# Routed experts of a float32 attention and feed-forward layer: blocks of 128 rows of one expert each become blocks of four 32-row parts, each part with an expert of its own

## The diff under test

Each expert's rows are rounded up to 32 instead of 128. A block is still 128 gathered rows, but consists of four parts of 32 rows, and each part has its own expert; the worst case needs 20 blocks (80 parts). A part's matmuls have a stationary operand of 32 columns and write 32 PSUM partitions of their own. The first part reads its weights in place, through the register as before; the weights of the other three are copied into one of two sets of buffers, two parts' inner weights (128x1024) by ScalarE, one part's by VectorE, and the three parts' third matrices (128x512) by VectorE. The bias row selector is spread over 128 columns by GpSimd for each block. The output product is cut into two halves of 256 columns.

```diff
-NB = (TOP * T - NE) // P + NE
-CONSTS = 15
-BLOCKS_MAX = 32
+PARTS = 4
+ROWS = P // PARTS
+NB = -(-((TOP * T - NE) // ROWS + NE) // PARTS)
+NQ = NB * PARTS
+COPY_ACT = (1, 2)
+COPY_DVE = (3,)
+CONSTS = 13
+BLOCKS_MAX = NB
...
+        homes = ((39, 52, 58), (80, 88, 94))
+        part_w = [[None] + [at(first * KB, f"part_w{i}{x}", [P, 2, C, P]) for x, first in enumerate(homes[i], 1)] for i in range(2)]
+        part_w3 = [[None] + [at((first + 4) * KB, f"part_w3{i}{x}", [P, E]) for x, first in enumerate(homes[i], 1)] for i in range(2)]
+        ended = at(56 * KB, "ended", [P, NQ, NE])
+        row_hot = at(108 * KB, "row_hot", [P, 2, P], F32R)
...
-                dst = bank[2 + i % 2][:, 0:2 * P]
-                w = res[:, bass.ds(e, 1), 0:2 * C * P].rearrange("p o (a c n) -> p (o a) c n", a=2, c=C)
+                pe.wait_ge(w_copied_act, len(COPY_ACT) * (i + 1))
+                if COPY_DVE:
+                    pe.wait_ge(w_copied_dve, len(COPY_DVE) * (i + 1))
+                own = res[:, bass.ds(e, 1), 0:2 * C * P].rearrange("p o (a c n) -> p (o a) c n", a=2, c=C)
                 for c in range(C):
-                    pe.matmul(dst.rearrange("p (a n) -> p a n", a=2), turned_x[:, i % 2, c, :], w[:, :, c, :],
-                              start=c == 0, stop=False)
-                pe.matmul(dst, expert_hot[:, i:i + 1].to_broadcast([P, P]), b12[:, :], start=False,
-                          stop=True).then_inc(rt_inner, 1)
+                    for x in range(PARTS):
+                        w = own if x == 0 else part_w[i % 2][x]
+                        pe.matmul(bank[2 + i % 2][part(x), 0:2 * P].rearrange("p (a n) -> p a n", a=2),
+                                  turned_x[:, i % 2, c, part(x)], w[:, :, c, :], start=c == 0, stop=False)
+                pe.wait_ge(rows_hot, i + 1)
+                pe.matmul(bank[2 + i % 2][:, 0:2 * P], row_hot[:, i % 2, :], b12[:, :], start=False, stop=True).then_inc(rt_inner, 1)
...
-                pe.matmul(bank[6 + i % 2][:, :], routed_ht[:, i % 2, :],
-                          res[:, bass.ds(e, 1), 2 * C * P:2 * C * P + E].rearrange("p o n -> p (o n)"),
-                          start=True, stop=True).then_inc(rt_out, 1)
+                pe.wait_ge(w3_copied, i + 1)
+                own = res[:, bass.ds(e, 1), 2 * C * P:RES].rearrange("p o n -> p (o n)")
+                for n in range(2):
+                    cols = slice(n * E // 2, (n + 1) * E // 2)
+                    for x in range(PARTS):
+                        w3_part = own if x == 0 else part_w3[i % 2][x]
+                        ins = pe.matmul(bank[6 + i % 2][part(x), cols], routed_ht[:, i % 2, part(x)], w3_part[:, cols],
+                                        start=True, stop=True)
+                ins.then_inc(rt_out, 1)
...
-                e = pe.value_load(expert_i[0:1, i:i + 1], min_val=0, max_val=NE - 1)
+                e = pe.value_load(expert_i[0:1, i * PARTS:i * PARTS + 1], min_val=0, max_val=NE - 1)
...
+            def routed_weights(i):
+                if i == 0:
+                    act.wait_ge(experts_ready, 1)
+                    act.wait_ge(res_loaded, NE * 32)
+                    act.wait_ge(h2_ready, 4)
+                    act.wait_ge(tokens_found, 1)
+                if i == 1:
+                    act.wait_ge(y_ready, B)
+                if i >= 2:
+                    act.wait_ge(rt_inner, i - 1)
+                for x in COPY_ACT:
+                    n = i * PARTS + x
+                    e = act.value_load(expert_i[0:1, n:n + 1], min_val=0, max_val=NE - 1)
+                    nc.scalar.copy(part_w[i % 2][x][:, :, :, :].rearrange("p a c n -> p (a c n)"),
+                                   res[:, bass.ds(e, 1), 0:2 * C * P].rearrange("p o n -> p (o n)")).then_inc(w_copied_act, 1)
+            routed_weights(0)
             routed_copy(0)
             for i in range(NB):
                 if i + 1 < NB:
                     routed_copy(i + 1)
+                    routed_weights(i + 1)
...
+            def spread_hot(i):
+                if i == 0:
+                    pool.wait_ge(experts_ready, 1)
+                if i >= 2:
+                    pool.wait_ge(rt_inner, i - 1)
+                nc.gpsimd.tensor_copy(row_hot[:, i % 2, :].rearrange("p (x n) -> p x n", x=PARTS),
+                                    expert_hot[:, i * PARTS:(i + 1) * PARTS].unsqueeze(2).to_broadcast([P, PARTS, ROWS])
+                                    ).then_inc(rows_hot, 1)
             pool.wait_ge(tokens_ready, 1)
             pool.wait_ge(h2_ready, 4)
-            for i in range(NB):
+            for i in range(XBUF):
+                fetch_rows(i)
+            for i in range(2):
+                spread_hot(i)
+            for i in range(XBUF, NB):
                 fetch_rows(i)
                 if i >= XBUF + 3:
                     send_rows(i - XBUF - 3)
+                spread_hot(i - XBUF + 2)
             for i in range(NB - XBUF - 3, NB):
+                if i + 5 < NB:
+                    spread_hot(i + 5)
...
-            link(nc.vector.tensor_tensor(over_e[:, :, :], counts[:, B, :].unsqueeze(2).to_broadcast([P, NE, B]),
-                                         tile_starts[:, :].unsqueeze(1).to_broadcast([P, NE, B]), ALU.is_gt))
-            link(nc.vector.reduce_sum(blocks_e[:, :], over_e[:, :, :], AX_X))
+            link(nc.vector.tensor_scalar(blocks_e[:, :], counts[:, B, :], 0.5 * (ROWS - 1), 1.0 / ROWS, ALU.add, ALU.mult))
+            link(nc.vector.tensor_scalar(blocks_e[:, :], blocks_e[:, :], ROUND, None, ALU.add))
+            link(nc.vector.tensor_scalar(blocks_e[:, :], blocks_e[:, :], ROUND, None, ALU.subtract))
             link(nc.vector.tensor_tensor(sums_e[:, :, :], blocks_e[:, :].unsqueeze(1).to_broadcast([P, NE, NE]), earlier_e[:, :, :],
                                          ALU.mult))
             link(nc.vector.reduce_sum(first_e[:, :], sums_e[:, :, :], AX_X))
             link(nc.vector.scalar_tensor_tensor(out=r2[:, :, :], in0=first_e[:, :].unsqueeze(1).to_broadcast([P, B, NE]),
-                                                scalar=float(P), in1=counts[:, 0:B, :], op0=ALU.mult, op1=ALU.add))
+                                                scalar=float(ROWS), in1=counts[:, 0:B, :], op0=ALU.mult, op1=ALU.add))
...
-            ended = block_hot[:, :, :].rearrange("p n i -> p (n i)")[:, 0:NB * NE].rearrange("p (i e) -> p i e", e=NE)
-            link(nc.vector.tensor_tensor(ended, end_e[:, :].unsqueeze(1).to_broadcast([P, NB, NE]),
-                                         block_no[:, 0:NB].unsqueeze(2).to_broadcast([P, NB, NE]), ALU.is_le))
-            link(nc.vector.reduce_sum(expert_f[:, 0:NB], ended, AX_X))
-            link(nc.vector.tensor_scalar(expert_f[:, 0:NB], expert_f[:, 0:NB], float(NE - 1), None, ALU.min))
-            link(nc.vector.tensor_copy(expert_i[:, 0:NB], expert_f[:, 0:NB]))
-            nc.vector.tensor_scalar(expert_hot[:, 0:NB], expert_f[:, 0:NB], own_row[:, :], None,
+            link(nc.vector.tensor_tensor(ended[:, :, :], end_e[:, :].unsqueeze(1).to_broadcast([P, NQ, NE]),
+                                         part_no[:, 0:NQ].unsqueeze(2).to_broadcast([P, NQ, NE]), ALU.is_le))
+            link(nc.vector.reduce_sum(expert_f[:, 0:NQ], ended[:, :, :], AX_X))
+            link(nc.vector.tensor_scalar(expert_f[:, 0:NQ], expert_f[:, 0:NQ], float(NE - 1), None, ALU.min))
+            link(nc.vector.tensor_copy(expert_i[:, 0:NQ], expert_f[:, 0:NQ]))
+            nc.vector.tensor_scalar(expert_hot[:, 0:NQ], expert_f[:, 0:NQ], own_row[:, :], None,
                                     ALU.is_equal).then_inc(experts_ready, 1)
...
+            def routed_weights(i):
+                if not COPY_DVE:
+                    return
+                if i == 0:
+                    dve.wait_ge(res_loaded, NE * 32)
+                    dve.wait_ge(h2_ready, 4)
+                if i == 1:
+                    dve.wait_ge(y_ready, B)
+                if i >= 2:
+                    dve.wait_ge(rt_inner, i - 1)
+                for x in COPY_DVE:
+                    n = i * PARTS + x
+                    e = dve.value_load(expert_i[0:1, n:n + 1], min_val=0, max_val=NE - 1)
+                    nc.vector.tensor_copy(part_w[i % 2][x][:, :, :, :].rearrange("p a c n -> p (a c n)"),
+                                          res[:, bass.ds(e, 1), 0:2 * C * P].rearrange("p o n -> p (o n)")).then_inc(w_copied_dve, 1)
+            def routed_w3(i):
+                if i == 0:
+                    dve.wait_ge(experts_ready, 1)
+                    dve.wait_ge(res_loaded, NE * 32)
+                if i == 1:
+                    dve.wait_ge(y_ready, B)
+                if i >= 2:
+                    dve.wait_ge(rt_out, i - 1)
+                for x in range(1, PARTS):
+                    n = i * PARTS + x
+                    e = dve.value_load(expert_i[0:1, n:n + 1], min_val=0, max_val=NE - 1)
```

(30 more changed lines are left out.)

## The program it belongs to

```python
    def _L0_ffn_ref(x, router_w, router_b, router_bias, ew1, eb1, ew2, eb2, ew3, eb3, sw1, sb1, sw2, sb2, sw3, sb3):
        ...
        _, idx = jax.lax.top_k(masked, K)
        vals = (jnp.take_along_axis(scores, idx, axis=1) * SCALE).astype(x.dtype)
        gate = jnp.zeros((T, E), x.dtype).at[jnp.arange(T)[:, None], idx].add(vals)

        def step(y, p):
            w1, b1, w2, b2, w3, b3, ge = p
            h = jax.nn.silu(xt @ w1 + b1) * (xt @ w2 + b2)
            return (y + ge[:, None] * (h @ w3 + b3), None)
        y, _ = jax.lax.scan(step, jnp.zeros_like(xt), (ew1, eb1, ew2, eb2, ew3, eb3, gate.T))
        z = jax.nn.silu(xt @ sw1 + sb1) * (xt @ sw2 + sb2) @ sw3 + sb3
        return (y + z).reshape(shape)
    x = x + _L0_xattn_ref(_layernorm(x, axis=-1), ctx_4096, ctx_4096, pos_BxS2, mask_BxSxS2_ik0, L0_xattn_Wq, L0_xattn_Wk, L0_xattn_Wv, L0_xattn_Wo)
    x = x + _L0_ffn_ref(_layernorm(x, axis=-1), L0_ffn_router_w, L0_ffn_router_b, L0_ffn_router_bias, L0_ffn_ew1, L0_ffn_eb1, L0_ffn_ew2, L0_ffn_eb2, L0_ffn_ew3, L0_ffn_eb3, L0_ffn_sw1, L0_ffn_sb1, L0_ffn_sw2, L0_ffn_sb2, L0_ffn_sw3, L0_ffn_sb3)
    return x
```

## The kernel as it stood

| | |
|---|---|
| median time of three runs | 813.33 us (813.2 to 814.99) |
| profiled execution: its time, its span | 814.11 us, 812.3 us |
| TensorE matmul busy | 748.7 us, 92% |
| TensorE weight load busy (beside the matmuls) | 619.2 us, 76% |
| VectorE busy | 592.5 us, 73% |
| ScalarE busy | 299.7 us, 37% |
| GpSimd busy | 312.1 us, 38% |
| chain that ended last | TensorE 70%, VectorE 19%, ScalarE 3% |

### Profiler output for the unedited kernel

How to read it: one execution, slowest core, us unless ns; L and a number is a source line. 1 busy time by engine, 2 the same in 40 slices (tenths; PEclk the granted TensorE clock), 3 DMA queues, 4 the chain that set the end, 5 groups by cost and what they waited for, 6 DMA issues and landing times.

```text
span 812.3 us, 11239 instructions
## 1 busy us (share of the span) xinstructions
PE 748.7 (92%) x3771; PEld 619.2 (76%) x3771; DVE 592.5 (73%) x1003; ACT 299.7 (37%) x869; POOL 312.1 (38%) x298
## 2 busy tenths in 40 slices
PE   2989999999999999999999999999998979999980
PEld 2867887888788878878887887888776757777750
DVE  6789887886888698778869877886888586333335
ACT  2634434441543334244424434442444341222211
POOL 3573234331623343253315235322422413565532
PEclk9999999999999999999999999999999999999995
DMA  9120021002102010210101021002048405454528
GB/s 352 52 91 40 1 78 52 2 0 78 52 0 77 0 52 0 77 52 0 38 40 52 0 77 52 0 0 42 1 165 314 171 4 194 143 158 163 166 95 313
DMA packets 22723, 65.90 MB, mean 81 GB/s; under 512 B 5491, under 2 KB 5619, under 8 KB 20262
## 3 DMA queue, kind: packets, MB, share of 16 engines
q1 hardware_dynamic: 16582, 47.17, 15.9%
q0 software_dynamic: 4960, 16.26, 6.3%
q10 hardware_dynamic: 1152, 2.10, 0.7%
HBM read 53.19 MB, written 12.32 MB: 81 GB/s over the span
## 4 chain that ended last, share of the span: by engine, by line
PE 70%; DVE 19%; ACT 3%; issue 3%; POOL 2%; DMA 2%; ACTq 0%; DVEq 0%; POOLq 0%
PE bank_ps L568 16%; PE bank_ps L570 16%; PE bank_ps L569 16%; PE bank_ps L826 7%; PE bank_ps L672 4%; PE bank_ps L845 3%; PE bank_ps L680 3%; ACT sb_probs L963 2%; DVE sb_probs L1349 2%; DVE sb_rope_b L1320 2%; DVE sb_rope_b L1319 2%; DVE sb_capped L1328 2%; PE bank_ps L811 2%; DVE sb_rope_a L1318 2%; DVE sb_neg_max L1333 1%
## 5 line engine op out<-in xcount | busy, mean ns | idle before, releaser
L963 ACT ACTIVATE sb_probs<-sb_capped,sb_neg_max 128x128 f32<-128x128 f32 x256 | 99.8, 391 | 93.9 <-DVE sb_neg_max L1333 93.9
L1124 POOL TENSOR_TENSOR sb_q_t<-sb_rope_a,sb_rope_b 128x512 f32<-128x512 f32 x64 | 82.7, 1292 | 114.2 <-DVE sb_rope_b L1320 114.2
L568 PE MATMUL bank_ps<-sb_act_hi,sb_wq_lo 128*128 128x512 f32 x256 | 103.6, 405 | 0.1
L568 PE MATMUL bank_ps<-sb_wo_hi,sb_o_lo 128*128 128x512 f32 x256 | 101.6, 397 | 2.3 <-DVE sb_o_lo L1361 2.2
L570 PE MATMUL bank_ps<-sb_act_hi,sb_wq_hi 128*128 128x512 f32 x256 | 100.3, 392 | 0.0
L570 PE MATMUL bank_ps<-sb_wo_hi,sb_o_hi 128*128 128x512 f32 x256 | 99.8, 390 | 0.0
L569 PE MATMUL bank_ps<-sb_act_lo,sb_wq_hi 128*128 128x512 f32 x256 | 99.8, 390 | 0.0
L569 PE MATMUL bank_ps<-sb_wo_lo,sb_o_hi 128*128 128x512 f32 x256 | 99.7, 390 | 0.0
L1091 POOL TENSOR_TENSOR sb_wq_lo<-sb_wq_raw,sb_wq_hi 128x512 fp32r<-128x512 f32 x32 | 41.3, 1292 | 102.7 <-ACT sb_wq_hi L894 102.7
L971 ACT CAST sb_o_hi<-bank_ps 128x512 fp32r<-128x512 f32 x64 | 37.6, 588 | 116.5 <-PE bank_ps L570 116.4
L956 ACT CAST sb_probs_hi<-bank_ps 128x512 fp32r<-128x512 f32 x64 | 37.6, 587 | 98.3 <-PE bank_ps L680 98.3
(11 more groups left out here) (235 smaller groups left out, 1591.6 us busy)
## 6 DMA issues: line engine op xcount, KB each, us to landing
sb_wq_raw<-wq SPq DMA_DIRECT2D x8, 1024.0 KB, 4.8
sb_wo_raw<-wo SPq DMA_DIRECT2D x8, 1024.0 KB, 4.8
sb_res<-w SPq DMA_DIRECT2D x16, 512.0 KB, 6.5
sb_wkv_raw<-wkv SPq DMA_DIRECT2D x8, 512.0 KB, 5.5
sb_res<-w SPq DMA_DIRECT2D x16, 256.0 KB, 7.1
sb_acc<-x SPq DMA_DIRECT2D x2, 1024.0 KB, 9.2
rows_scratch<-sb_q_t SPq DMA_DIRECT2D x8, 256.0 KB, 4.3
sb_gather_y<-y_scratch SPq DMA_DIRECT2D x8, 256.0 KB, 6.5
```

The lines of the kernel that those rows point to most:

```text
L568: pe.matmul(out_ap, st_lo, mv_hi, start=first, stop=False)
L963: ins = nc.scalar.activation(probs[:, s % 2, j, :], capped[:, s % 2, j, :], ACT.Exp, bias=neg_max[:, s % 2, j:j + 1], scale=1.0, accum_out ...
L1124: nc.gpsimd.tensor_tensor(dst, rope_a[:, part, :], rope_b[:, part, :], ALU.add).then_inc(roped, 1)
```

## Expected

TensorE was taken to set the pace: 20 blocks at 6.0 us, 120 against 100.8 for 31 before, 19 more; about 2.5 of first copies and 1.1 less on GpSimd made +20, so 834 us, range 787 to 872.

## Measured

Change in run time: -1.3%.

The changed kernel takes 803.22 us (median of four runs, 802.63 to 803.54) against 813.44 us before: a ratio of 0.987, 95% interval 0.986 to 0.988. The forecast was slower, 834 us; it is 10 us (1.3%) faster. The profiled execution has a span of 800.8 us, where that of before had 812.3.

What follows compares the result with a forecast made beforehand.

Steps and rivals of the forecast that it cites:

- how many parts overlap: TensorE's block loop: only two neighbouring parts' passes overlap, so a block costs 5.8 us plus about 0.2, 20 blocks 120.
- The rival with all four parts overlapping: Block loop: all four parts overlap, TensorE and ScalarE hold blocks at 3.4 to 3.6 us, kernel 786; faster given 0.34.
- The sizes of the copies: Weight copies per block, said to fit under TensorE's time: ScalarE 2 x about 1.1 us, VectorE 0.69 plus three of some 0.4.
- The head of the loop: Before the first blocks: about 2.5 us of weight copies stand ahead of them.
- GpSimd's pass over the block table: GpSimd's 3.15 us pass over the block table shrinks to 320/496, 1.1 us less.

## Looking back

### Why the prediction was wrong

**The step that failed: how many parts overlap.** The prediction took 5.8 to 6.0 us a block, on the ground that the two float32 passes of one part follow each other, that passes start in program order, and that therefore only two parts overlap at a time. In the trace after, the first passes of all four parts start within 0.01 us of each other, their second passes 0.22 us later, and the inner product of four parts takes 1.86 us instead of the 3.44 assumed, the output 1.0 instead of 1.72. A part's second pass does not hold back the next part's first. With all parts sent to the same 32 columns the inner product took 7.02 us and the kernel 949.4, so the overlap is due to the columns and not to narrow matmuls being short. The Trainium skill, "TensorE: Matmul & The Clock Gate", Part 3, says that matmuls keep program order in start and end. With the four chunks of a part issued in a row (849.4 us, 4.52 for the inner product), the second part's first pass started at 731.00, ahead of three passes of the first part (731.21, 731.43, 731.64): here the measurement decides, and it differs from the Trainium skill.

**The main cause of the measured outcome.** The kernel gets faster because all four parts of a block run side by side, so that there are 11 blocks fewer and each costs 4.30 us, not the 6.0 forecast. It gains only 10 us because 4.30 is still 1.05 more than before. Eleven blocks fewer, at 3.25 us each, save 35.8 us. The 20 that are left cost 4.30 us each instead of 3.25, which gives back 20 x 1.05 = 21 us. That leaves 14.8; the traces show the loop 14.1 us shorter. At its head and behind it 2.6 us of that are lost, which leaves the 11.5 between the profiled spans. The 1.05 has two parts, and the runs separate them:

- 0.42 us a block is VectorE's register loads. Each of its four copies per block first loads the number of an expert into a register, which takes 0.30 us, and works on the register for another 0.19. Three of the four copies start 0.3 to 0.6 us late for it in a steady block (1.25 us of such waits a block, and none for another engine). VectorE's round is 4.30 us, longer than TensorE's. With fixed addresses instead of the loads, and all the copies in place, a block took 3.87 us and the kernel 793.4. That run took out the loads, the operations and the addresses in registers together; how they share the 0.42 was not measured.
- 0.63 us a block is TensorE's own. With no copies and no waits for them a block still took 3.88 us and the kernel 788.4. Passes of one width follow each other as fast as before (0.22 us), and the steps at the four changes between narrow and full-width matmuls are longer: 0.33 for 0.22 from the last inner pass to the bias row (a full-width matmul), 0.32 for 0.11 from there to the output, 0.33 for 0.22 from the output to the transposes (full-width too), and 0.15 more in all from there to the next inner product. The Trainium skill, "TensorEngine Tiling (Array Packing)", Key Properties, says that a change of the tiling mode drains TensorE; the trace agrees in that the time is lost at those changes. No run took a change of width away alone, so that the changes cause the 0.63 is a reading of the trace and not shown.

**The rival with all four parts overlapping** had the right mechanism, but 3.4 to 3.6 us a block and 786 us for the kernel, because it counted the copies by their busy time (0.69 and three of 0.4 on VectorE, two of 1.1 on ScalarE) and nothing for the register loads or for changes of width. The sizes of the copies were right: 0.69, 0.44 and 1.05 us. The copying itself is indeed hidden, as 3.87 with copies and 3.88 without them show. That 803.2 lies inside the stated range of 787 to 872 is luck: the overlap was taken too small, and what stands beside the passes was taken too cheap, and the two errors partly cancel.

**The head of the loop**: 2.5 us of copies were forecast; TensorE waited 3.1 us for the first one of VectorE, and the first inner product began 2.1 us later than before. Nothing was forecast for what came behind the wait: TensorE's granted clock was 0.50, the lower of its two levels, and the first inner product took 3.16 us instead of 1.86. Without copies it began 3.05 us sooner and took 1.87 at a granted clock of 1.00.

**GpSimd's pass over the block table**: 1.1 us less was forecast by its elements (320 for 496), from the 3.15 of before; it took 2.85 us, only 0.3 less. A third fewer elements took a tenth less time.

### What to carry to other kernels

When a block is padded for its group, four groups in column strips of their own can run side by side (32 passes in 1.86 us here), if the program lets the strips take turns matmul by matmul; four matmuls of one strip in a row cost 46 us on top of 803 here. Before such a change, cost the helpers by their whole round on their engine, with the register loads before each copy from a register's address, and not by their busy time: that round became the new limit. A copy with such a load took 0.75 us from its start to the next one's at least, however short it was, so fewer and larger copies per load would be the next thing to try; no run here did. And reckon with a loss on TensorE where full-width and narrow matmuls alternate, 0.63 us for four changes here by the trace.

### What the runs showed of the hardware

- Four float32 matmuls of 32 columns each, with different moving data and in different column strips, ran nearly in the time of one of 128: 32 passes in 1.86 us, where 8 passes of 128 columns took 1.73 before. In the same strip they took 7.02.
- TensorE starts matmuls of a free column strip ahead of earlier ones that wait for theirs: with two matmuls of a part in a row nothing was lost (1.0 us for 16 passes), with four in a row the inner product took 4.52 us, each part's first pass starting when three of the eight passes of the part before it were left.
- A copy on VectorE from a register's address was held up by 0.3 to 0.6 us, in three of four cases of a steady block, by the load of that register and the operations on it, though nothing else stood in its way. Such copies started 0.75 us apart at the least, behind one of 0.69 us as behind one of 0.43; at fixed addresses three of 0.43 took 1.15 together.
- After TensorE had stood still for 3.1 us (in another run 2.1) its granted clock was 0.50 (0.52) in the next inner product, which took 3.16 us (3.50); without such a wait it was 1.00 and 1.87 us.
